# The opening of a fused layer on Trainium2: a down product, its low parts and a first tile's norm put in another order

## The chip, the cores and the metric

The kernel runs on all 8 cores of one Trainium2 chip. A core has TensorE (matrix products), VectorE, ScalarE and GpSimd (elementwise work), and SyncE, which here issues nearly all DMA transfers. In the rows these are PE (with PEld for its weight loads), DVE, ACT, POOL and SP. Each engine works through its own queue in order; engines wait for one another through semaphores. The time is the device time of the slowest core in microseconds.

## The reference

Two blocks follow each other on x of shape (2, 2048, 512), float32.

```python
# block 0: adapter with one expert per batch element, then a layer norm
hidden = gelu(x @ down_W.T + down_b)
hidden = hidden @ Wsel.T + bsel + domain_emb[idx]
y = hidden @ up_W.T + up_b + x
x0 = layernorm(y) * ln_gamma + ln_beta
# block 1: a transformer layer, gated
h = layernorm(x0) * gamma1 + beta1
Q, K, V = h @ Wq + bq, h @ Wk + bk, h @ Wv + bv      # 16 heads of 32
attn = softmax(causal(Q K^T / sqrt(32)))
x1 = x0 + (attn V) @ Wo + bo
x2 = x1 + gelu(layernorm(x1) @ W1 + b1) @ W2 + b2
out = x0 + g * (x2 - x0)
```

## The kernel before, in words

Four cores share a batch element. Each computes keys and values of all 2048 rows, and queries, attention and the MLP for its own 512. The change lies in the function `project`, some 150 us long, which does block 0, the second norm and the projections to Q, K, V. The stages behind it (attention, MLP) are not touched.

`project` goes through four windows m of 512 rows, each of four tiles t of 128 rows. Every float32 operand of a product is split in two parts, hi (rounded to the fp32r type) and lo (the rest), and `product3` (L55) issues three matmuls for each step k: hi x hi, hi x lo, lo x hi. So each operand needs a pass for hi and a subtraction for lo before TensorE may use it.

The steps of a window are these. `down(m)` (L1108): the transposed rows xt times the down weights, 12 matmuls, into `ps_mid`. `gelu(m)` (L644) on ScalarE writes hid and its hi part, `hidden_low(m)` (L851) on VectorE the lo part. `expert(m)` (L1123), `domain_hi` (L653) and `domain_low` (L857) follow in the same manner. `up(m, t)` (L1145; `first_up`, L1133, for window 0) gives the rows y of a tile. Then come the two norms: `measure(m, t, ln)` (L868) on VectorE for mean and variance, `inverse(m, t, ln)` (L514) on GpSimd for 1/sqrt, and with ln = 1 also the shift, `centre` (L883) and `norm` (L891) on VectorE for x0, `normalise(m, t)` (L682) on ScalarE for nrm. `transposes(m, t)` (L1154) turns nrm on TensorE, `affine(m, t)` (L689) on ScalarE applies gamma and beta and writes ht_hi, `h_lo(m, t)` (L527) on GpSimd writes ht_lo. `main(unit)` (L1188) is one 128x512 product for values ("v", per tile) or keys or queries ("k", "q", per 128 columns), 12 matmuls. VectorE empties the banks for values (`value`, L925) and writes the lo part of keys (`low`, L915); ScalarE writes the hi part (`high`, L662).

The order of the work is written out by hand, one list per engine: GpSimd from L563, ScalarE from L703, VectorE from L970, TensorE from L1233, SyncE from L378. There is no planner. A table, `turn0` (L195), says in which order the eight measurements of a window stand, and the semaphore counts are worked out from it.

In the opening, VectorE splits the down weights and window 0's xt, then the up weights `wup` (L835 to L840) and the expert weights `wexp` (L842 to L849). GpSimd gathers the expert weights by an indirect DMA (L502), and prepares `up_b` (L506 to L511). SyncE waits for `stage_split` 2, the end of wup's split, before it loads the key weights into the same staging space (L390), and the value bias and window 1's rows stand behind that; it waits for `xt_split` 2 before it loads window 2's xt (L394). The next window's xt has its hi part from ScalarE (`xt_high`, L637) and its lo part from GpSimd (`xt_low`, L540), four steps of 128x512. The value weights have their hi part from ScalarE in one pass (L658), lo from GpSimd for step 0 and from VectorE for steps 1 to 3.

`keep_busy(n)` (L1228) issues n small 128x128 float32 products of the identity on TensorE; each stands as two instructions in the trace. TensorE's list begins with keep_busy(20), down(0), keep_busy(8), expert(0), keep_busy(6), first_up, keep_busy(6), transposes(0, 0), down(1), transposes(0, 1), main((0, "v", 0)), expert(1).

## Time and profile before

| | before |
|---|---|
| median of 3 runs | 475.16 us (472.71 to 475.51) |
| profiled execution, its own time | 472.46 us |
| its span on the slowest core (core 0) | 470.7 us |
| spans of the 8 cores | 462.2 to 470.7 us |
| TensorE busy | 438.1 us (93%) |
| VectorE busy | 285.9 us (61%) |
| GpSimd busy | 231.4 us (49%) |
| ScalarE busy | 209.4 us (44%) |
| mean granted clock of core 0 | 0.982 |

The busy shares are averages over the whole program; the first 60 us look different from the rest. All times inside the trace count from the span's start on core 0. A timeline row gives start, duration, engine, source line, operation, tiles and shapes, the number of instructions merged, and in brackets how long the engine had been idle and what released it. Matmuls are pipelined: a matmul of 512 columns that shows 0.39 us is followed by the next after 0.23 us.

### The profile page before, as it was taken

To read this page: it belongs to the slowest core of one execution; us is meant where nothing else is said; L and a number is where in the kernel's file an instruction comes from. 1 tells how busy PE (TensorE), PEld (TensorE's weight loads), DVE (VectorE), ACT (ScalarE), POOL (GpSimd) and SP (SyncE) were. 2 spreads that over 40 slices of the span, in tenths; PEclk is the share of its full clock that TensorE was granted. 3 is DMA by queue.
4 is the path that set the end of the run, shared out by engine and by line. 5 is a ranking of instruction groups with operands and counts; after the bars stand their busy time and mean duration, and the time that the engine had idled before them with its cause. 6 is when DMAs were issued, how large, how long until landed. Compare 5 with 4: busy or idle time off the path is not lost. (4 is left out here: it accounts for less than half of the span.)

```text
span 470.7 us, 7967 instructions; the slowest of 8 cores (462.2 to 470.7 us)
## 1 busy us (share of the span) xinstructions
PE 438.1 (93%) x2990; PEld 323.6 (69%) x2990; DVE 285.9 (61%) x551; ACT 209.4 (44%) x399; POOL 231.4 (49%) x302
## 2 busy tenths in 40 slices
PE   8788989999979997899999999999999889999996
PEld 7656867887858885544654565566678768888884
DVE  4589977949633885577586755556204577733533
ACT  3348358194654640344354438536642462332210
POOL 1299887959752220165134805736612566545500
PEclk9899999999999999799999999999999899999999
DMA  6991267271299689813348266004005234321003
GB/s 164 325 289 41 87 173 173 76 203 47 80 183 186 166 202 248 182 25 68 70 101 191 69 136 143 16 3 113 4 1 143 86 98 109 106 72 42 0 1 91
DMA packets 36042, 53.12 MB, mean 113 GB/s; under 512 B 3344, under 2 KB 13712, under 8 KB 36000
## 3 DMA queue, kind: packets, MB, share of 16 engines
q1 hardware_dynamic: 35648, 52.22, 43.3%
q8 instruction: 24, 0.39, 0.3%
q10 hardware_dynamic: 322, 0.31, 0.2%
q14 instruction: 16, 0.13, 0.1%
q0 software_dynamic: 32, 0.07, 0.0%
HBM read 39.68 MB, written 12.19 MB: 110 GB/s over the span
## 5 line engine op out<-in xcount | busy, mean ns | idle before, releaser
L1596 ACT ACTIVATE probs<-ps_s 128x512 f32<-128x512 f32 (+9 forms) x172 | 76.5, 510 | 99.3 <-PE ps_s L1734 95.0
L1723 PEld LDWEIGHTS ps_s<-q_stack,k_stack 98*128 98x128 f32 x288 | 47.3, 191 | 26.1 <-ACT probs L1596 20.4
L1723 PE MATMUL ps_s<-q_stack,k_stack 98*128 98x256 f32 (+15 forms) x288 | 64.2, 316 | 0.4 <-ACT probs L1596 0.4
L1631 DVE TENSOR_REDUCE mpart<-ps_m 128x1 f32<-128x512 f32 x72 | 47.6, 688 | 25.7 <-PE ps_m L109 25.6
L1953 POOL TENSOR_TENSOR w_lo<-w_stage,w_hi 128x512 fp32r<-128x512 f32 x28 | 42.3, 1535 | 31.6 <-ACT w_hi L1978 31.6
L109 PE MATMUL ps_m<-k_stack,q_stack 96*128 96x512 f32 x120 | 53.4, 453 | 3.9 <-DVE mpart L1634 1.8
L1567 POOL TENSOR_TENSOR pair<-probs 128x480 f32<-128x480 f32 (+3 forms) x48 | 46.9, 1005 | 3.8 <-ACT probs L1596 3.8
L1634 DVE CUSTOM_DVE_ANT_0 junk_b<-ps_m,mask_keys 128x512 bf16<-128x512 f32 x48 | 32.4, 690 | 25.1 <-PE ps_m L109 24.4
L1751 PE MATMUL ps_o<-probs,v_all 128*32 128x256 f32 (+15 forms) x576 | 44.2, 379 | 1.1 <-ACT o_sb L1583 1.1
L1563 POOL COPY pair<-probs 128x128 f32<-128x128 f32 x12 | 3.5, 291 | 76.4 <-ACT probs L1596 52.8
L109 PEld LDWEIGHTS ps_m<-k_stack,q_stack 96*128 96x128 f32 x120 | 22.8, 192 | 22.7 <-DVE mpart L1631 13.8
L2077 DVE CAST act_hi<-act_f 128x512 fp32r<-128x512 f32 x16 | 8.3, 519 | 40.5 <-ACT act_f L2013 40.5
L2013 ACT ACTIVATE act_f<-ps_h,col_c 128x512 f32<-128x512 f32 x16 | 11.0, 685 | 48.0 <-PE ps_h L59 48.0
L57 PE MATMUL ps_main<-ht_hi,wk_hi 128*128 128x512 f32 x64 | 26.4, 412 | 3.2 <-POOL ht_lo L529 3.2
L686 ACT ACTIVATE nrm<-xn,shift_a,rstd_a 128x512 f32<-128x512 f32 x16 | 13.0, 810 | 34.8 <-POOL shift_a L525 34.8
L529 POOL TENSOR_TENSOR ht_lo<-htf,ht_hi 128x512 fp32r<-128x512 f32 x16 | 21.0, 1311 | 12.0 <-ACT ht_hi L701 12.0
L57 PE MATMUL ps_main<-wv_hi,ht_hi 128*128 128x512 f32 x64 | 25.8, 403 | 1.0 <-POOL ht_lo L529 1.0
L59 PE MATMUL ps_main<-ht_hi,wk_lo 128*128 128x512 f32 x64 | 25.7, 402 | 0.0
L58 PE MATMUL ps_main<-ht_lo,wk_hi 128*128 128x512 f32 x64 | 25.7, 402 | 0.0
L57 PE MATMUL ps_acc<-w_hi,act_hi 128*128 128x512 f32 x64 | 25.0, 391 | 0.5 <-DVE act_lo L2079 0.5
L59 PE MATMUL ps_main<-wv_hi,ht_lo 128*128 128x512 f32 x64 | 25.3, 395 | 0.0
L58 PE MATMUL ps_main<-wv_lo,ht_hi 128*128 128x512 f32 x64 | 25.2, 394 | 0.0
(253 smaller groups left out, 1050.5 us busy)
## 6 DMA issues: line engine op xcount, KB each, us to landing
k_stack<-k_scratch SPq DMA_DIRECT2D x48, 256.0 KB, 5.4
k_scratch<-qk_out SPq DMA_DIRECT2D x16, 512.0 KB, 7.0
w_stage<-in_w SPq DMA_DIRECT2D x28, 256.0 KB, 3.1
xn<-in_x SPq DMA_DIRECT2D x4, 1024.0 KB, 9.9
xtf<-in_xt SPq DMA_DIRECT2D x3, 1024.0 KB, 7.2
q_stack<-q_scratch SPq DMA_DIRECT2D x9, 256.0 KB, 7.5
q_scratch<-qk_out SPq DMA_DIRECT2D x3, 512.0 KB, 10.2
xtf<-in_xt SPq DMA_DIRECT2D x4, 256.0 KB, 5.8
```

What stands on the lines that cost most here:

```text
L57: pe.matmul(out, left[0], right[0], start=start, stop=False)
L58: pe.matmul(out, left[0], right[1], start=False, stop=False)
L59: return pe.matmul(out, left[1], right[0], start=False, stop=stop)
L109: return pe.matmul(ps, q_stack[0:KROWS, h, q * P:(q + 1) * P], k_stack[0:KROWS, c, h, :], start=True, stop=True)
L529: pool.tensor_tensor(hts[m % 2][1][:, :, tile_of(t)], in_parts(htf[t % 2][:, :]), hts[m % 2][0][:, :, tile_of(t)].bitcast(F32), ALU.subtra ...
L1567: pool.tensor_tensor(pair[:, h, offset(n):end], first[:, h, offset(n):end], second[:, h, offset(n):end], ALU.add).then_inc(pair_added, 1)
L1596: nc.scalar.activation(probs[n % PROBS][:, h:h + together, off:end], scored.rearrange("p (h t) -> p h t", h=together), ACT.Exp, scale=SCAL ...
L1631: nc.vector.tensor_reduce(out, ps[:, :], AX.X, ALU.max).then_inc(unit_free, 1)
L1634: nc.vector.tensor_tensor_reduce(junk[:, i % RING, :], ps[:, :], mask[:, :], 1.0, LOWEST, ALU.add, ALU.max, out).then_inc(unit_free, 1)
L1723: mm = pe.matmul(ps_s[s % SCORE_BANKS][:, at:at + end - off], ks[g % 2][0:MROWS, k // CT, h, k % CT * P:(k % CT + 1) * P], qs[g % 3][0:MRO ...
L1751: mm = pe.matmul(ps_o[h * DH:(h + 1) * DH, off:end], v_all[:, k, g * P + h * DH:g * P + (h + 1) * DH], probs[n % PROBS][:, h, off:end], st ...
L1953: pool.tensor_tensor(halves(n)[1], staged(n), halves(n)[0].bitcast(F32), ALU.subtract).then_inc(w_split, 1)
```

## The change

Nothing that is computed changes; the work is ordered and divided differently.

- VectorE: wup's split moves from before the expert weights to behind `hidden_low(0)`. Tile 0's norm and second measurement come ahead of tile 1's first. VectorE takes steps 2 and 3 of window 1's xt_lo (`next_low`) and steps 2 and 3 of the value weights' hi part (`values_high`), with a cast. Key splits, hidden_low, domain_low and evacuations are interleaved differently up to the end of window 1.
- GpSimd: the subtraction for `up_b` waits for `hid_split` 1. Of window 1's xt_lo it does steps 0 and 1 only. The shift is one instruction in place of two, everywhere. The order up to xt_low(2, .) differs; `h_lo(0, t)` and the inverses change places.
- ScalarE: `normalise(0, 0)` comes ahead of `values_high`, which is half as wide; gelu(1), domain_hi(1), gelu(2), domain_hi(2) stand elsewhere.
- TensorE: down(1) comes right behind first_up, with transposes(0, 0) after its second step; keep_busy(6) ahead of it is gone and keep_busy(20) stands behind it. transposes(0, 2) and (0, 3) go into the middle of value products 1 and 2. down(2) goes behind key product 2, expert(2) behind key product 3, and up(2, 0), up(2, 1) behind value product (1, 0). The first value product waits for its weights step by step.
- SyncE waits for VectorE's half of xt_lo as well before it loads window 2's xt.

```diff
-    turn0 = {tile: i for i, tile in enumerate([(0, 0), (1, 0), (0, 1), (2, 0), (1, 1), (3, 0), (2, 1), (3, 1)])}
+    tile_turns = [[(0, 0), (1, 0), (0, 1), (2, 0), (1, 1), (3, 0), (2, 1), (3, 1)]] * WINDOWS
+    tile_turns[0] = [(t, ln) for t in range(TT) for ln in range(2)]
...
             sp.wait_ge(xt_split, 2)
+            sp.wait_ge(xt_half_split, KD)
             load_xt(2)
...
-            pool.wait_ge(expert_loaded, 16)
+            pool.wait_ge(hid_split, 1)
             pool.tensor_tensor(up_b[SHARE:P, :], row[SHARE:P, R_UP_B, :], up_b[SHARE:P, :].bitcast(F32),
...
-                    pool.tensor_tensor(shift[:, t:t + 1], mean_var[:, 1, t, 0:1], rstd[:, 1, t:t + 1], ALU.mult)\
-                        .then_inc(shift_done, 1)
-                    pool.wait_ge(shift_done, 2 * (TT * m + t) + 1)
-                    pool.tensor_scalar(shift[:, t:t + 1], shift[:, t:t + 1], -1.0, None, ALU.mult).then_inc(shift_done, 1)
+                    pool.tensor_scalar(shift[:, t:t + 1], mean_var[:, 1, t, 0:1], rstd[:, 1, t:t + 1], -1.0,
+                                       ALU.mult, ALU.mult).then_inc(shift_done, 1)
...
+            inverse(0, 0, 0)
             xt_low(1, 0)
             xt_low(1, 1)
-            inverse(0, 0, 0)
-            xt_low(1, 2)
+            inverse(0, 0, 1)
             inverse(0, 1, 0)
-            xt_low(1, 3)
-            inverse(0, 0, 1)
-            inverse(0, 2, 0)
             values_low(0)
             inverse(0, 1, 1)
+            h_lo(0, 0)
+            inverse(0, 2, 0)
+            h_lo(0, 1)
+            inverse(0, 2, 1)
             inverse(0, 3, 0)
-            h_lo(0, 0)
-            inverse(0, 2, 1)
-            h_lo(0, 1)
             inverse(0, 3, 1)
+            h_lo(0, 2)
+            inverse(1, 0, 0)
             keys_low(0)
-            h_lo(0, 2)
+            h_lo(0, 3)
+            inverse(1, 1, 0)
             keys_low(1)
-            h_lo(0, 3)
-            inverse(1, 0, 0)
             xt_low(2, 0)
-            inverse(1, 1, 0)
...
             domain_hi(0)
             xt_high(1)
+            normalise(0, 0)
             values_high()
-            normalise(0, 0)
             affine(0, 0)
+            gelu(1)
             normalise(0, 1)
-            gelu(1)
             affine(0, 1)
+            domain_hi(1)
             normalise(0, 2)
-            domain_hi(1)
...
-            gelu(2)
             affine(1, 0)
             normalise(1, 2)
             high((0, "k", 2))
+            gelu(2)
             affine(1, 1)
-            domain_hi(2)
             normalise(1, 3)
             high((0, "k", 3))
+            domain_hi(2)
             affine(1, 2)
...
+            def next_low(k):
+                dve.wait_ge(xt_hi, KD + 1 + k // 2)
+                dve.wait_ge(down_done, 1)
+                ins = nc.vector.tensor_tensor(xts[1][:, k, :], xtf[:, k, :], xts[0][:, k, :].bitcast(F32), ALU.subtract)
+                if k == KD - 1:
+                    ins.then_inc(xt_half_split, 1)
+
+            def values_high(k):
+                dve.wait_ge(w_loaded[1], 16)
+                nc.vector.tensor_copy(wv_split[0][:, k, :], wv_stage[:, k, :]).then_inc(wv_rest_split, 1)
...
             first_up()
-            keep_busy(6)
-            transposes(0, 0)
-            down(1)
+            down(1, lambda k: transposes(0, 0) if k == 1 else None)
+            keep_busy(20)
             transposes(0, 1)
             main((0, "v", 0))
             expert(1)
-            transposes(0, 2)
-            main((0, "v", 1))
-            transposes(0, 3)
+            main((0, "v", 1), lambda k: transposes(0, 2) if k == 1 else None)
             up(1, 0)
             up(1, 1)
-            main((0, "v", 2))
+            main((0, "v", 2), lambda k: transposes(0, 3) if k == 1 else None)
...
             main((0, "k", 1))
-            down(2)
             transposes(1, 0)
             main((0, "k", 2))
+            down(2)
             transposes(1, 1)
+            main((0, "k", 3))
             expert(2)
-            main((0, "k", 3))
             transposes(1, 2)

+            main((1, "v", 0))
             up(2, 0)
             up(2, 1)
-            main((1, "v", 0))
```

VectorE's list for window 0 and the beginning of window 1 becomes: hidden_low(0), wup's split, domain_low(0), measure(0,0,0), centre(0,0), norm(0,0), measure(0,0,1), next_low(2), next_low(3), measure(0,1,0), centre(0,1), values_high(2), values_high(3), norm(0,1), measure(0,1,1), values_low(1), measure(0,2,0), values_low(2), centre(0,2), values_low(3), hidden_low(1), norm(0,2), measure(0,2,1), measure(0,3,0), centre(0,3), domain_low(1), norm(0,3), measure(0,3,1), keys_high(0), keys_high(1), value 0, residual(1,0), measure(1,0,0), centre(1,0), keys_high(2), keys_high(3), value 1, residual(1,1), measure(1,1,0), norm(1,0), keys_low(2), keys_low(3), centre(1,1), and on as before with small exchanges.

## Rows read from the trace of the kernel before

**Rows 1.** The cores: span and mean granted clock of each.

```profile
core 0: 470.7 us, clock 0.982
...
core 3: 462.2 us, clock 0.993
```

**Rows 2.** Windows of core 0: stretch, length, busy time by engine, clock, DMA.

```profile
17.00:18.00 1.00, 1.00 (x3) 0.80 (x4) 0.00 (x0) 0.00 (x0) 0.00 (x0) 0.57 1.01 340
30.00:40.00 10.00, 6.17 (x30) 4.59 (x29) 9.86 (x20) 6.95 (x14) 8.93 (x18) 1.00 0.63 172
50.00:60.00 10.00, 10.00 (x45) 8.12 (x45) 9.55 (x19) 1.51 (x2) 9.34 (x15) 1.00 0.05 20
```

**Rows 3.** Timeline of TensorE: start, duration, line, operation, count, idle before.

```profile
16.93 0.58 PE L57 MATMUL ps_mid<-hid_hi,wexp_hi 128*128 128x512 f32 x1 [1.89 <-DVE hid_lo L854]
...
28.64 1.50 PE L1231 MATMUL ps_tr<-ident 128*128 128x128 f32 x12
32.30 0.66 PE L1160 MATMUL ps_main<-ident,nrm 128*128 128x128 f32 x4 [2.16 <-ACT nrm L686]
...
38.08 0.50 PE L57 MATMUL ps_main<-wv_hi,ht_hi 128*128 128x512 f32 x1 [1.03 <-POOL ht_lo L529]
...
45.39 0.66 PE L1160 MATMUL ps_main<-ident,nrm 128*128 128x128 f32 x4 [0.31 <-ACT nrm L686]
...
55.18 0.39 PE L57 MATMUL ps_main<-ht_hi,wk_hi 128*128 128x512 f32 x1
...
62.41 0.50 PE L57 MATMUL ps_mid<-xt_hi,wdown_hi 128*128 128x512 f32 x1 [1.61 <-POOL xt_lo L543]
...
73.61 0.50 PE L57 MATMUL ps_up<-wup_hi,dom_hi 128*128 128x512 f32 x1 [0.64 <-DVE dom_lo L859]
...
92.16 0.48 PE L57 MATMUL ps_mid<-xt_hi,wdown_hi 128*128 128x512 f32 x1
```

**Rows 4.** Timeline of VectorE, the opening.

```profile
14.24 1.35 DVE L843 SCALAR_TENSOR_TENSOR wexp_f<-wexp_g,idf,wexp_f 128x128 f32<-128x128 f32 x1
...
16.10 0.69 DVE L854 TENSOR_TENSOR hid_lo<-hid,hid_hi 128x512 fp32r<-128x512 f32 x1
...
22.63 0.70 DVE L879 BATCH_NORM_STATS2 stats_a<-ps_main 128x6 f32<-128x512 f32 x1 [2.70 <-PE ps_main L1140]
...
39.31 2.50 DVE L908 CAST wk_hi<-v_all 128x512 fp32r<-128x512 f32 x4
...
43.27 3.36 DVE L912 TENSOR_TENSOR wk_lo<-v_all,wk_hi 128x512 fp32r<-128x512 f32 x2
46.55 0.68 DVE L933 TENSOR_TENSOR v_all<-ps_main,row_a 128x512 f32<-128x512 f32 x1
...
52.37 0.74 DVE L897 SCALAR_TENSOR_TENSOR xn<-xn,rstd_a,row_a 128x512 f32<-128x512 f32 x1
```

**Rows 5.** Timeline of GpSimd, the opening and the third window's low parts.

```profile
14.01 1.44 POOL L510 TENSOR_TENSOR up_b_rows<-row_a,up_b_rows 64x512 fp32r<-64x512 f32 x1
22.66 2.54 POOL L543 TENSOR_TENSOR xt_lo<-xtf,xt_hi 128x512 fp32r<-128x512 f32 x2 [7.21 <-issue]
...
29.49 0.66 POOL L517 TENSOR_SCALAR veps_a<-mean_var_a 128x1 f32<-128x1 f32 x1
...
43.10 1.29 POOL L560 TENSOR_TENSOR wk_lo<-v_all,wk_hi 128x512 fp32r<-128x512 f32 x1
...
48.42 1.30 POOL L529 TENSOR_TENSOR ht_lo<-htf,ht_hi 128x512 fp32r<-128x512 f32 x1 [0.63 <-ACT ht_hi L701]
...
60.65 1.71 POOL L543 TENSOR_TENSOR xt_lo<-xtf,xt_hi 128x512 fp32r<-128x512 f32 x1
...
89.67 1.30 POOL L543 TENSOR_TENSOR xt_lo<-xtf,xt_hi 128x512 fp32r<-128x512 f32 x1
```

**Rows 6.** Timeline of ScalarE: high parts of the second and fourth window's transposed rows.

```profile
21.46 2.01 ACT L642 ACTIVATE xt_hi<-xtf 128x1024 fp32r<-128x1024 f32 x2 [2.32 <-DMA xtf<-in_xt]
...
76.01 1.99 ACT L642 ACTIVATE xt_hi<-xtf 128x1024 fp32r<-128x1024 f32 x2
```

More of the change, by code:

```diff
@@ L193, in looks_after, with norm_turn @@
         return range(len(looks) * i // slots, len(looks) * (i + 1) // slots)
-    turn0 = {tile: i for i, tile in enumerate([(0, 0), (1, 0), (0, 1), (2, 0), (1, 1), (3, 0), (2, 1), (3, 1)])}
+    tile_turns = [[(0, 0), (1, 0), (0, 1), (2, 0), (1, 1), (3, 0), (2, 1), (3, 1)]] * WINDOWS
+    tile_turns[0] = [(t, ln) for t in range(TT) for ln in range(2)]
+    def norm_turn(m, t, ln):
+        return 2 * TT * m + tile_turns[m].index((t, ln))
     def tile_of(t):
@@ L659, in values_high @@
                 act.wait_ge(w_loaded[1], 16)
[L660 removed]
+                k = slice(0, KD // 2)
+                nc.scalar.activation(wv_split[0][:, k, :], wv_stage[:, k, :], ACT.Copy).then_inc(w_hi, 1)
             def high(unit):
@@ L833, in _ @@
             assert steps[0] == PREP, steps[0]
-            wup4 = [w[:, :].rearrange("p (k n) -> p k n", k=KD) for w in wup]
-            dve.wait_ge(up_loaded, 16)
-            nc.vector.tensor_copy(wup4[0], stage[:, :, A:2 * A]).then_inc(stage_split, 1)
-            dve.wait_ge(stage_split, 1)
-            nc.vector.tensor_tensor(wup4[1], stage[:, :, A:2 * A], wup4[0].bitcast(F32), ALU.subtract)\
-              .then_inc(stage_split, 1)
             dve.wait_ge(expert_loaded, 16)
@@ L970, in _ @@
             hidden_low(0)
+            wup4 = [w[:, :].rearrange("p (k n) -> p k n", k=KD) for w in wup]
+            dve.wait_ge(up_loaded, 16)
+            nc.vector.tensor_copy(wup4[0], stage[:, :, A:2 * A]).then_inc(stage_split, 1)
+            dve.wait_ge(stage_split, 1)
+            nc.vector.tensor_tensor(wup4[1], stage[:, :, A:2 * A], wup4[0].bitcast(F32), ALU.subtract)\
+              .then_inc(stage_split, 1)
             domain_low(0)
@@ L973, in _ @@
             centre(0, 0)
+            norm(0, 0)
+            measure(0, 0, 1)
+            next_low(2)
+            next_low(3)
             measure(0, 1, 0)
-            norm(0, 0)
             centre(0, 1)
-            measure(0, 0, 1)
+            values_high(2)
+            values_high(3)
+            norm(0, 1)
+            measure(0, 1, 1)
+            values_low(1)
             measure(0, 2, 0)
-            values_low(1)
-            norm(0, 1)
+            values_low(2)
             centre(0, 2)
-            measure(0, 1, 1)
+            values_low(3)
+            hidden_low(1)
+            norm(0, 2)
+            measure(0, 2, 1)
             measure(0, 3, 0)
-            values_low(2)
-            norm(0, 2)
             centre(0, 3)
-            values_low(3)
-            measure(0, 2, 1)
+            domain_low(1)
             norm(0, 3)
-            hidden_low(1)
             measure(0, 3, 1)
-            for k in range(KD):
-                keys_high(k)
+            keys_high(0)
+            keys_high(1)
             value((0, "v", 0))
-            domain_low(1)
-            keys_low(2)
-            keys_low(3)
-            value((0, "v", 1))
             residual(1, 0)
@@ L1002, in _ @@
             centre(1, 0)
+            keys_high(2)
+            keys_high(3)
+            value((0, "v", 1))
             residual(1, 1)
             measure(1, 1, 0)
-            value((0, "v", 2))
             norm(1, 0)
+            keys_low(2)
+            keys_low(3)
             centre(1, 1)
             measure(1, 0, 1)
+            value((0, "v", 2))
             residual(1, 2)
@@ L1018, in _ @@
             centre(1, 3)
+            low((0, "k", 0))
             measure(1, 2, 1)
-            low((0, "k", 0))
             norm(1, 3)
+            low((0, "k", 1))
             measure(1, 3, 1)
-            low((0, "k", 1))
+            low((0, "k", 2))
             hidden_low(2)
-            low((0, "k", 2))
+            low((0, "k", 3))
             domain_low(2)
-            low((0, "k", 3))
             residual(2, 0)
@@ L1107, in _, with down @@
         def _(pe):
-            def down(m):
+            def down(m, between=None):
                 if m:
                     pe.wait_ge(xt_split, m + 1)
+                if m == 1:
+                    pe.wait_ge(xt_half_split, KD)
                 if m:
@@ L1120, in down @@
                                     k == 0, k == KD - 1)
-                last.then_inc(down_done, 1)
+                    if k == KD - 1:
+                        last.then_inc(down_done, 1)
+                    if between is not None:
+                        between(k)
             def expert(m):
@@ L1220, in main @@
                 for k in range(KD):
+                    if unit == (0, "v", 0) and k:
+                        pe.wait_ge(wv_rest_split, KD // 2 + k)
                     last = product3(pe, ps[:, columns_of(unit)], [z[:, k, :] for z in left], [z[:, k, :] for z in right],
```

18 lines of the change are left out of this document (9 added, 9 removed).

## The prediction

> **What bounds the kernel now.** I read the cores first. Core 0 is the slowest and core 3, with the same program, is 8.5 us shorter at a clock higher by 0.011 [rows 1]: what TensorE is granted moves a core by several microseconds, more than I expect of any single edit here. Then I read the windows. From 50 to 60 us TensorE is busy throughout, but from 30 to 40 us only 6.17 us, while VectorE has 9.86 and GpSimd 8.93 [rows 2]. So the opening hangs on the two elementwise engines, and what follows hangs on TensorE. The timeline of TensorE names the gaps: 1.89 us for the low part of the hidden rows, 2.16 and 0.31 for normalised rows, 1.03 for the first ht_lo, 1.61 for the third window's xt_lo, 0.64 for dom_lo [rows 3]. They add up to 7.6 us, the most that filling every gap can return. After the 1.89 the clock fell: 0.57 of full speed in the stretch 17 to 18 [rows 2], the lower of the two levels (1.2 GHz) for part of it.
>
> **Part 1: wup's split behind hidden_low, up_b's subtraction behind hid_split.** Before, VectorE's 128x128 product for wexp took 1.35 us, while GpSimd subtracted up_b from 14.01 to 15.45 [rows 4, 5]; the cast and subtraction after it ended at 16.10. That 128x128 operation began before GpSimd was done and ended just behind it: an operation that needs some 0.3 us by its size waited. Now VectorE reaches it when wup's split formerly began, 1.4 us earlier, and alone, so all three end near 13.7. ScalarE's high part ends at 14.6, so hid_lo (0.69 us) runs 14.65 to 15.35 and expert(0) starts near 15.4 in place of 16.93: 1.5 us, and the gap shrinks to about 0.3. What is pushed back: wup's split and GpSimd's 1.44 us now both start at 15.35. If they do not disturb each other, wup is ready at 16.6; if VectorE waits for GpSimd, at 17.5. domain_low stands behind it and would otherwise run at 17.2. I take the late value, so dom_lo ends at 18.3 and first_up starts at 18.4, against some 20.6 before: 2.2 us on core 0, which includes its low clock, and about 1 on a core whose clock held. SP waits for the same split before it loads the key weights, and the value bias and the second rows are queued behind; their first reader is the cast at 39.31, which had no wait before it [rows 4]. The issue moves by some 3 us to 17.5 and then has over 20 us until that reader, so I cost it at nothing; its upper bound is those 3 us, and it would stand as a wait at that cast.
>
> **Part 2: tile 0's norm undisturbed, low parts on two engines.** Its statistics start at 20.2 in place of 22.63 [rows 4]. Before, the second inverse waited behind GpSimd's four xt_lo and began at 29.49; shift, ScalarE's pass and the transposes followed by 32.30: 2.8 us [rows 3, 5]. Now GpSimd does two, which can't start before the high part: the transfer of the second window is not moved, ScalarE starts at 21.46 [rows 6], the first half is there at 22.5, and two take 2.54 [rows 5], so 25.1. VectorE's two need 1.4 us alone and up to 3.4 as the key weights' pair did [rows 4]; they end between 25.5 and 27. I take 26.5, near first_up's end at 26.4 (18.4 + 8.0), so down(1) starts at 26.5. The inverse, one small GpSimd operation shorter, gives nrm at 27.4; two of down's four steps reach 27.9, so the transposes placed there wait for nothing. down(1) ends at 29.7. keep_busy(20) is 40 of the pieces of which 12 took 1.50 [rows 3]: 4.9 us, to 34.6. Tile 1's nrm is there at 32.4 and ht_lo(0,0) at 32.6, so this filler itself ends last: some 1.9 us of filler lie on the path. transposes(0,1) end at 34.9, and the first value product starts there: **3.2 us before 38.08**.
>
> A row and a rule about pairs of engines. GpSimd's wk_lo ran 43.10 to 44.39, and VectorE's two, issued at 43.27, took 3.36 together, 1.7 each, where 0.69 is the time of such an operation [rows 4, 5]. The Trainium skill, SBUF — State Buffer, section "Who interferes with whom", has it that VectorE's operations with two SBUF inputs contend with GpSimd's reads, and that the loser of this lock fully blocks. The rows agree. By that rule the late ends above hold; without it the opening would be up to 1 us earlier.
>
> **Part 3: does it last to the keys?** A tile costs 3.7 us from the end of its transposes (46.05) to its ht_lo (49.72) [rows 3, 5]. Tile 1: 34.9 + 3.5 = 38.4. Its product's first half is done at 39.8, and transposes(0,2) wait for nrm until 40.3, as ScalarE has domain_hi and GpSimd the ht_lo ahead of it. By the same steps value product 2 starts at 44.4 (h_lo(0,2) now stands behind the inverse of (0,3,1)), transposes(0,3) end at 46.2, value product 3 starts at 49.8, and TensorE would be at keys' product 0 at 53.5. It needs keys_low(3) from VectorE. Before, that ended at 46.63. Now it stands behind what ran from 46.55 to the end of norm at 53.11, less one value evacuation: 6.0 us [rows 4]. VectorE also gained two xt_lo (1.4 to 3.4) and two wv_hi (by the casts of wk, 2.50 for four, 1.25 for two [rows 4]): 2.6 to 4.7, taken as 3.6. It starts 2.4 earlier. 46.6 + 6.0 + 3.6 - 2.4 = 53.8. So **1.4 us of the 3.2 are left at 55.18** [rows 3]; the rest is given back to VectorE and to ht_lo. The value weights' split on three places is covered: ScalarE's half ends at 28.3, and VectorE's last at 34.5, before step 3 at 36.7. The shift in one operation saves 0.3 us a tile of GpSimd, off the path. The waits per k of the first value product cost nothing I can see.
>
> **Part 4: the third window's down product.** It waited 1.61 us for xt_lo, which ended at 62.36 [rows 3, 5]. It now stands behind key product 2, which TensorE ends near 62.7, and xt_lo, held by later statistics, ends near 63: 0.3 of wait is left of 1.61. But gelu(2) now stands behind ScalarE's affine(1,0), the pass for (1,2) and the copy of k2, and so ends near 69.1 instead of 66.8; expert(2) waits some 0.9 us, up(2,0) 0.4 after its new place behind value product (1,0). Gaps here: 1.6 us against 2.25. TensorE is 2.2 us early at the end of up(2,1), but VectorE's fourth window starts at up(2,0), at 74.2 in place of 73.61. The next gate is down(3) at 92.16: its last xt_lo ended at 90.97 [rows 3, 5], so 1.2 us of slack. That chain is GpSimd's, from ScalarE's high part at 76.01 [rows 6], which comes some 0.5 earlier. So down(3) can be 1.5 us early by GpSimd and 2.2 by TensorE. Behind it the order is unchanged and TensorE sets the pace.
>
> **Sum.** 1.5 to 2.2 us; as I took contended durations throughout I take 2.0. The profiled execution took 472.46 (470.7 of span, 1.76 around it), below the median of 475.16. 472.46 - 2.0 = 470.5 for a profile like it, and 475.16 - 2.0 = **473.2** for the median. What a measurement can tell from no change is about 1%, 4.75 us.
>
> **Rivals.**
> *The opening pays in full.* If VectorE's pairs don't block and the keys' split keeps up, the 3.2 us stay, 2.25 us of gaps go, and the new waits (0.5 + 0.5 + 0.3) come off: about 4.2, so 471.0; a core that keeps its clock in the opening would add part of a microsecond. For it: VectorE's load is my softest term. Against it: 9.55 busy of 10 in 50 to 60 [rows 2].
> *It is swallowed.* Filler and VectorE give it all back by 55.18, or the clock falls once elsewhere (a fall costs 1 to 2 us): 475.2.
> *Slower: the fourth window starts late.* gelu(2) and domain_hi(2) stand behind work that waits for VectorE and GpSimd. If VectorE does not start earlier and pays 4.7, norm(1,2) is over 2 us late, gelu(2) ends near 71.5, up(2,0) starts at 76.5 and down(3) at 93.9: 1.7 later, 477 with the clock's answer to the new gap. It decides once up(2,0) starts later than 73.61 + 1.19 = 74.8.
> *It does not do what it says:* tile 0's transposes wait behind down(1) for xt_lo as before, because VectorE's two come at 27 or later. Then the first value product starts at 35.5, not 34.9; this is inside the forecast.
>
> **How the numbers follow.** Forecast (0.5 to 3.5 faster) 0.55; in full, 3.5 to 6 faster, 0.25, of which a good half is over 4.75, and some of the forecast's own spread in clock; swallowed 0.10; slower 0.10. Range: from 469.5, for the full case with a better clock, to 476.5, for the swallowed one with one more fall. Faster by over 1% 0.18, within 0.78, slower 0.04.
>
> **What would show it.** expert(0) at 15.4, first_up near 18.4, first value product near 35, key product 0 near 53.8, no wait over 0.5 us before down(2), down(3) near 90.5. Wrong if the first value product starts after 37, if key product 0 starts before 52.5 or after 55.5, or if up(2,0) starts after 74.8.

## The result, and the profile after

The changed kernel took 471.82 us in the median (467.79 to 477.4, 19 runs), the kernel before 474.96 (469.22 to 479.6, 19 runs), and the ratio, which leaves disturbed runs out, is **0.9941 of before, 95% interval 0.9913 to 0.997**, some 2.8 us faster. The forecast was 2.0 us. In a second set of runs (e10) it was 0.9916 (0.9854 to 0.9979).

The cores of the changed kernel, span and mean granted clock:

```profile
core 0: 465.7 us, clock 0.994
core 1: 463.4 us, clock 0.994
...
core 6: 472.7 us, clock 0.976
core 7: 470.3 us, clock 0.996
```

The slowest core had a low clock from 110 us on (0.96 to 150 us, 0.87 to 200, 0.96 to 250), behind the change, so its whole span tells little about the edit. I read when each step starts, on all eight cores, and take core 1, whose clock held up to 150 us, for single rows. TensorE there, start, duration, operation, idle before:

```profile
15.08 0.47 PE L57 MATMUL ps_mid<-hid_hi,wexp_hi 128*128 128x512 f32 x1 [0.45 <-DVE hid_lo L850]
17.67 0.50 PE L57 MATMUL ps_main<-wup_hi,dom_hi 128*128 128x512 f32 x1 [0.32 <-DVE dom_lo L855]
26.40 0.47 PE L57 MATMUL ps_mid<-xt_hi,wdown_hi 128*128 128x512 f32 x1 [0.47 <-issue]
...
34.71 0.48 PE L57 MATMUL ps_main<-wv_hi,ht_hi 128*128 128x512 f32 x1
...
40.65 0.66 PE L1186 MATMUL ps_main<-ident,nrm 128*128 128x128 f32 x4 [0.40 <-ACT nrm L689]
...
45.42 0.50 PE L57 MATMUL ps_main<-wv_hi,ht_hi 128*128 128x512 f32 x1 [0.86 <-POOL ht_lo L533]
...
51.47 0.50 PE L57 MATMUL ps_main<-wv_hi,ht_hi 128*128 128x512 f32 x1 [1.62 <-POOL ht_lo L533]
...
55.30 0.39 PE L57 MATMUL ps_main<-ht_hi,wk_hi 128*128 128x512 f32 x1
...
63.93 0.44 PE L57 MATMUL ps_mid<-xt_hi,wdown_hi 128*128 128x512 f32 x1
...
74.22 0.49 PE L57 MATMUL ps_up<-wup_hi,dom_hi 128*128 128x512 f32 x1
...
90.34 0.48 PE L57 MATMUL ps_mid<-xt_hi,wdown_hi 128*128 128x512 f32 x1
```

Set beside [rows 3]: expert(0) at 15.08 (16.93 before), the first value product at 34.71 (38.08), but key product 0 at 55.30 (55.18). **The opening's 3.4 us are gone by the keys.** Two waits for ht_lo, 0.86 and 1.62 us, and one of 0.40 us for a normalised row took most of them; the kernel before waited 0.31 us in that stretch. On all eight cores of the changed kernel key product 0 stands 20.6 us behind the first value product; before it was 17.1 to 17.4 (18.6 on cores 4 and 6). Then down(2) waits for nothing (1.61 before) and down(3) starts at 90.34 (92.16): 1.8 us, all from the second window. These two cores flatter the change a little, since core 0 of before lost clock ahead of 28 us (0.88). In the medians below the gain is 2.9 us at the first value product, 0.3 at key product 0 and 0.8 to 1.3 at down(3) and up(3,0). The ratio says 2.8 us (1.4 to 4.1 by its interval); what of it lies behind up(3,0) I did not follow.

The medians of the eight cores' starts, in us, with the experiments (told below) to be read from one table. "v0" and "k0" are value and key product 0 of window 0, "k0 to down(3)" is given as the range over the cores. A calm core, below, is one whose clock held and whose first steps started early:

| kernel | v0 | k0 | down(3) | up(3,0) | k0 to down(3) |
|---|---|---|---|---|---|
| before | 38.4 | 56.4 | 93.4 | 106.2 | 36.9 to 37.2 |
| changed | 35.5 | 56.1 | 92.6 | 105.4 | 35.0 to 38.4 |
| changed, again (e10) | 35.5 | 56.1 | 92.2 | 104.9 | 35.0 to 39.1 |
| e1 domain first | 35.7 | 56.3 | 92.0 | 104.8 | 34.9 to 37.1 |
| e2 opening only | 35.6 | 56.2 | 95.8 | 108.5 | 38.3 to 40.7 |
| e3 short filler | 34.3 | 55.0 | 91.3 | 104.0 | 35.0 to 39.3 |
| e4 wup first | 36.9 | 57.5 | 93.1 | 105.8 | 35.0 to 38.3 |
| e5 GpSimd's four | 38.2 | 58.8 | 95.9 | 108.6 | 35.0 to 38.5 |
| e6 early transposes | 35.6 | 54.5 | 91.2 | 103.9 | 35.8 to 38.0 |
| e7 store first | 35.2 | 55.8 | 90.8 | 103.5 | 34.9 to 35.1 |
| e8 combined | 34.2 | 55.2 | 89.9 | 102.7 | 34.2 to 35.0 |
| e9 all four | 35.1 | 54.2 | 90.0 | 102.7 | 35.8 |
| e11 ScalarE's values | 35.9 | 56.5 | 92.4 | 105.2 | 35.0 to 37.6 |
| e12 second window only | 38.8 | 55.9 | 90.4 | 103.1 | 34.2 to 35.2 |

The change has one wait that was not there before. On cores 0, 3, 4, 6 and 7 ScalarE's copy of key product 3 waited 0.2 to 2.0 us for a DMA; on 1, 2 and 5 it did not. ScalarE on core 0:

```profile
72.62 0.82 ACT L689 ACTIVATE nrm<-xn,shift_a,rstd_a 128x512 f32<-128x512 f32 x1 [0.21 <-POOL shift_a L528]
75.45 0.69 ACT L682 ACTIVATE qk_out<-ps_main,col_a 128x512 fp32r<-128x512 f32 x1 [2.01 <-DMA k_scratch<-qk_out]
76.04 0.68 ACT L658 ACTIVATE dom_hi<-ps_mid,bexp 128x512 fp32r<-128x512 f32 x1
```

and TensorE on the same core, at the end of that chain:

```profile
77.64 0.51 PE L57 MATMUL ps_up<-wup_hi,dom_hi 128*128 128x512 f32 x1 [1.91 <-DVE dom_lo L855]
```

Key product 3 goes out through the buffer of key product 0 (three buffers in turn), so it waits until that one is stored. SyncE issues this store behind the load of the fourth window's xt, and the load behind xt_lo of the third. On core 0 SyncE issued

```profile
65.25 0.38 SPq L377 DMA_DIRECT2D xtf<-in_xt  x1
65.74 3.02 SPq L426 DMA_DIRECT2D k_scratch<-qk_out  x2
```

in place of 62.45 and 64.45 before. Counted from key product 0, the store is issued no later than before (9.1 and 9.3 us behind it). What changed is that the load now stands 0.5 us ahead of the store and not 2.0, and that the copy which needs the buffer comes 16.7 us behind key product 0 and not 18.2. domain_hi(2), which the change puts behind the copy, waits with it, and up(2,0) with domain_hi.

The second thing that changed is the clock. Core 7 before, by windows (stretch, length, busy time by engine, clock, DMA):

```profile
14.00:28.00 14.00, 13.72 (x59) 10.18 (x59) 6.24 (x13) 4.41 (x6) 5.55 (x7) 0.90 0.98 316
28.00:42.00 14.00, 8.51 (x41) 6.98 (x40) 12.59 (x24) 7.91 (x15) 12.42 (x23) 0.88 0.61 207
```

and after:

```profile
14.00:28.00 14.00, 12.33 (x57) 8.47 (x56) 10.54 (x16) 3.87 (x5) 6.68 (x9) 1.00 0.99 315
28.00:42.00 14.00, 13.52 (x81) 10.98 (x80) 12.06 (x22) 9.15 (x17) 10.28 (x17) 1.00 0.52 170
```

TensorE is busy 13.52 of 14 us, 4.6 of them with filler, where it was busy 8.51. Every core of before fell to the lower level (1.2 GHz) once or twice between 14 and 42 us; no core of the changed kernel did, in either profile. (Of the kernels below with the same opening, one core in e1 and two in e6 fell between 14 and 28 us, ahead of the filler.) Over the runs that the ratios compare, the mean granted clock of the eight cores was 0.992 for the changed kernel, and 0.986 to 0.988 for the kernel before on the chips of the experiments.

### The profile page after: what moved, and what is told of

The parts are those of the page before. It is cut to its first block and busy times, and to the rows that moved or that the text cites. A ratio compares the mean times of both kernels' runs of the same rounds, so it can differ in the third digit from the quotient of the medians.

```text
span 472.7 us, 8013 instructions; the slowest of 8 cores (462.9 to 472.7 us)
## 1 busy us (share of the span) xinstructions
PE 443.5 (94%) x3018; PEld 325.9 (69%) x3018; DVE 286.7 (61%) x555; ACT 208.6 (44%) x399; POOL 226.8 (48%) x284
## 5 line engine op out<-in xcount | busy, mean ns | idle before, releaser
L1747 PEld LDWEIGHTS ps_s<-q_stack,k_stack 98*128 98x128 f32 x288 | 48.5, 195 | 26.0 <-ACT probs L1620 19.8
L1747 PE MATMUL ps_s<-q_stack,k_stack 98*128 98x256 f32 (+15 forms) x288 | 65.6, 321 | 0.4 <-ACT probs L1620 0.4
L109 PE MATMUL ps_m<-k_stack,q_stack 96*128 96x512 f32 x120 | 55.7, 473 | 3.7 <-DVE mpart L1658 1.7
L109 PEld LDWEIGHTS ps_m<-k_stack,q_stack 96*128 96x128 f32 x120 | 23.9, 202 | 23.8 <-DVE mpart L1655 14.6
```

Source lines behind the costliest of these rows:

```text
L109: return pe.matmul(ps, q_stack[0:KROWS, h, q * P:(q + 1) * P], k_stack[0:KROWS, c, h, :], start=True, stop=True)
L1747: mm = pe.matmul(ps_s[s % SCORE_BANKS][:, at:at + end - off], ks[g % 2][0:MROWS, k // CT, h, k % CT * P:(k % CT + 1) * P], qs[g % 3][0:MRO ...
```

## The experiments

Starts come from one profiled run of each, on eight cores; ratios from timed runs against before on the same chip. A ratio here is uncertain by some 0.5%, so the starts decide more than it does. The diffs are against the changed kernel, except for e12.

**e2 and e12: which half of the change gives the time?** e2 keeps the opening and takes the second window's order back:

```diff
-            transposes(1, 0)
-            main((0, "k", 2))
-            down(2)
+            down(2)
+            transposes(1, 0)
+            main((0, "k", 2))
             transposes(1, 1)
-            main((0, "k", 3))
-            expert(2)
+            expert(2)
+            main((0, "k", 3))
...
-            main((1, "v", 0))
             up(2, 0)
             up(2, 1)
+            main((1, "v", 0))
```

with gelu(2), domain_hi(2), hidden_low(2) and domain_low(2) placed as before.

> The opening of the changed kernel with the second window's order of the kernel before: down(2) ahead of key product 2, expert(2) ahead of key product 3, up(2,0) ahead of value product (1,0), gelu(2) and domain_hi(2) early on ScalarE, hidden_low(2) and domain_low(2) early on VectorE. Theory A (the opening gives only 0.3 to 1 us that last, down(2)'s place gives the rest): key product 0 starts as in the changed kernel, 55.3 on an undisturbed core, down(2) waits 2 to 3 us for xt_lo, which ends near 63.8, and down(3) starts within 1 us of the kernel before (92.2 undisturbed), ratio 0.996 to 1.000. Theory B (the opening carries the gain): down(2) waits no longer than the 1.6 us of before and down(3) is 1.5 us or more sooner than before, ratio 0.994.

Measured: 478.12 us (477.19 to 486.35, four runs, no interval; before 475.49 there), too few to call it slower. down(3) came at 95.8 in the median, 2.4 **later** than before and not level with it, as theory A had it. TensorE on core 3:

```profile
64.89 0.80 PE L57 MATMUL ps_mid<-xt_hi,wdown_hi 128*128 128x512 f32 x1 [2.92 <-POOL xt_lo L547]
...
77.55 0.50 PE L57 MATMUL ps_up<-wup_hi,dom_hi 128*128 128x512 f32 x1 [0.57 <-DVE dom_lo L855]
```

The wait for xt_lo grew from 1.61 to 2.92 (2.91 to 2.96 on all eight cores). The new opening hands the third window's low parts over later, so alone it costs these 1.3 us. The clock adds to it: on cores 0, 4 and 5 it held and down(3) came 38.3 us behind key product 0; on the other five it fell to 0.79 to 0.89 in the stretch 56 to 72 us, behind the wait, and there it came 39.7 to 40.7 us behind.

e12 is the converse: the kernel before with the second window's order of the changed one.

> The kernel before with the second window's order of the changed kernel alone: down(2) behind key product 2, expert(2) behind key product 3, up(2, 0) and up(2, 1) behind value product (1, 0), gelu(2), domain_hi(2), hidden_low(2), domain_low(2) placed as in the changed kernel; the opening is that of the kernel before. Theory A (by the time of key product 0 the opening's gain is gone, and the reordering gives what is left): key product 0 starts at 55.1 to 55.2 undisturbed as in the kernel before, down(2) near 63.9 without a wait since xt_lo ends at 62.4, down(3) 35 us behind key product 0 where the store does not hold ScalarE and 36.5 or more where it does; the store is asked for earlier than in the changed kernel (xt_lo ends 1.5 us sooner), so fewer cores wait. Median of down(3) 91.5 to 92.5 (before 93.4, changed 92.2 to 92.6); granted clock between 14 and 42 us falls on nearly every core as before; ratio to before 0.993 to 0.998. Theory B (the opening is needed for it): down(2), expert(2) or up(2, 0) wait 1 us or more, key product 0 to down(3) is 36.5 or more on every core, ratio 0.998 to 1.003.

Measured: key product 0 at 55.9 in the median (53.8 to 54.9 on the calmest three cores), no wait at down(2), down(3) 34.2 to 35.2 us behind key product 0 where before it was 36.9 to 37.2, down(3) at 90.4 and up(3,0) at 103.1, **3.0 us sooner than before and 1.8 to 2.2 sooner than the changed kernel** (each in one profile). One core waited for the store, 0.7 us. So the second window's reordering gives 2.0 to 2.7 us, and does not need the new opening: A, though down(3) came over 1 us sooner than A had it. TensorE on core 7:

```profile
53.84 0.40 PE L57 MATMUL ps_main<-ht_hi,wk_hi 128*128 128x512 f32 x1
...
88.08 0.48 PE L57 MATMUL ps_mid<-xt_hi,wdown_hi 128*128 128x512 f32 x1
```

The device time shows no gain, 0.9994 (0.995 to 1.0037), 474.01 against 474.48 us, though its interval leaves room for 2.4 us. The mean span of all eight cores, over the runs that the ratio compares, does: 464.07 against 466.66 us, 2.6 us less. For the changed kernel in e10 the same measure gives 465.46 against 467.56, 2.1 us less.

So what is the opening worth? Its mean clock is the better one, 0.992, where e12 has 0.988 and before 0.987. But in the profile of before the falls between 14 and 42 us (mean of the eight cores 0.94 up to 28 and 0.88 behind it) make up 0.005 of the mean clock, the whole difference, and they lie ahead of key product 0, whose median the change moved by 0.3 us. Core 7 of e12 is the one core with the old opening whose clock held from 14 to 42 us: its first value product starts at 36.74, 2.0 us behind core 1 of the changed kernel and not 3.4, and its key product 0 at 53.84, 1.0 us **sooner** than on the calmest core of the changed kernel (54.81). So the new opening keeps the clock, but its chain from first_up to the keys is longer (36.8 us on that calmest core, 34.4 on core 7), and by key product 0 the two are about even. That it gives device time at all is not shown.

**e1 and e7: is the store the new wait?** e1 takes domain_hi(2) and domain_low(2) out from behind the copy:

```diff
             normalise(1, 3)
+            domain_hi(2)
             high((0, "k", 3))
-            domain_hi(2)
             affine(1, 2)
...
+            domain_low(2)
             low((0, "k", 3))
-            domain_low(2)
```

> One exchange against the changed kernel: domain_hi(2) goes ahead of ScalarE's copy of key product 3, and domain_low(2) ahead of VectorE's low part of it. Theory A (a new wait): key product 3's copy waits for the store of key product 0 out of the same buffer, which stands on SP behind the load of the fourth window's xt; domain_hi(2), put behind that copy by the change, waits with it, and up(2,0) with domain_hi. Then the wait of 1.9 us ahead of up(2,0), seen on core 0 of the changed kernel, is gone on every core, up(2,0) starts 18.9 to 19.1 us behind key product 0 on all cores (now 18.9 on cores 1, 2, 5 and 20.0 to 21.0 on the others), and the median core is at down(3) 1 to 2 us sooner; device time 1 to 2 us below the changed kernel, ratio to before near 0.991. Theory B (the cores differ because of their clock, the store has no part): the wait stays on some cores, and the time is that of the changed kernel, ratio 0.994.

Measured: key product 0 to up(2,0) is 18.9 us on all eight cores, the wait there is gone. down(3) came only 0.6 us sooner in the median, and four cores (0, 3, 5, 6) still had it late: ScalarE still waited 1.5 to 2.2 us ahead of the copy, and affine(1, 2) and the fourth window's high part behind it. Ratio 0.999 (0.9941 to 1.0039). A holds for up(2,0); its 1 to 2 us at down(3) do not. e7 takes away what makes the copy wait:

```diff
+                if n == 0:
+                    store((n, "k", 0))
                 if n + 3 <= LAST:
                     sp.wait_ge(xt_split, n + 3)
                     stand_alone(sp, passed)
                     load_xt(n + 3)
...
-                store((n, "k", 0))
+                if n:
+                    store((n, "k", 0))
```

> One exchange on SyncE against the changed kernel: the store of key product 0 is issued ahead of the load of the fourth window's xt, not behind it. In the trace so far, ScalarE's copy of key product 3 waited 2.0 to 2.2 us for that store on some cores, 0 on others, and down(3) stands 36.4 to 38.4 us behind key product 0 on those and 35.0 on the others. Theory A (that store is the new wait): no core waits there, up(2,0) starts 18.9 us behind key product 0 on all cores and down(3) 34.9 to 35.3 behind it, the median core is 1.5 to 2 us sooner at down(3) than in the changed kernel (92.6, now near 91); device time near 0.989 to 0.992 of before. Theory B (the transfer is slow whatever its place, as the cores of a pair share a memory): some cores still wait 1 us or more, down(3) stays apart by core.

Measured: ScalarE waits for no store on any core, and down(3) stands 34.9 to 35.1 us behind key product 0 on all eight. The store is issued 7.9 us behind key product 0, where it was 9.1. SyncE on core 0:

```profile
63.08 0.57 SPq L426 DMA_DIRECT2D k_scratch<-qk_out  x1
63.82 0.53 SPq L377 DMA_DIRECT2D xtf<-in_xt  x1
```

down(3) at 90.8 in the median, 1.8 us sooner than in the changed kernel. **Shown: the order of SyncE's queue made the new wait.** e12 says more of it: its copy stood still earlier (16.1 us behind key product 0) and its store was issued at 9.3, but with the load 2.0 us ahead of it, and seven of eight cores did not wait. This points to the load right ahead of the store rather than to the moment of issue, but it is argued, not shown. The ratio, 0.9977 (0.9923 to 1.0032), can't tell it from nothing or from the changed kernel.

**e6: what holds key product 0?**

```diff
-            main((0, "v", 2), lambda k: transposes(0, 3) if k == 1 else None)
+            transposes(0, 3)
+            main((0, "v", 2))
```

on top of e1's edit.

> As the kernel with domain_hi(2) and domain_low(2) ahead of key product 3's copies, and transposes(0, 3) ahead of value product 2 and not in its middle. There TensorE waits 0.86 us for ht_lo of tile 2 and then 1.6 us for that of tile 3. Theory A (the place of these transposes is what holds value product 3): the transposes fit in the first of these waits, value product 3 and key product 0 start 1.3 to 1.7 us sooner (53.6 to 54.0 for 55.3 undisturbed), but down(2) still starts near 63.8, since GpSimd's xt_lo ends there: the time is that of the kernel compared with, within 0.3 us at down(3). Theory B (GpSimd follows too): down(2) and down(3) are 1 us or more sooner as well, ratio 0.990 to 0.993.

Measured, TensorE on core 2, whose value product 2 starts at 45.05:

```profile
44.63 0.65 PE L1186 MATMUL ps_main<-ident,nrm 128*128 128x128 f32 x4 [0.46 <-ACT nrm L689]
...
49.43 0.50 PE L57 MATMUL ps_main<-wv_hi,ht_hi 128*128 128x512 f32 x1 [0.41 <-POOL ht_lo L533]
```

The transposes fit into a wait, value product 3 waits 0.41 us and not 1.62, key product 0 starts at 53.0 to 53.3 on calm cores (55.0 to 55.3) and 1.8 sooner in the median (e1). Most of it lasts: down(2) waited 0.6 us, and down(3) on calm cores came at 88.8 to 89.1 against 90.0 to 90.2 in e1. My theory A (GpSimd's xt_lo ends at 63.8 whatever happens) fell; it moved with the rest, as B has it, but for 0.8 us more between key product 0 and down(3). VectorE's key splits, which I had named as the bound, were not: 1.8 us were to be had ahead of them. 471.88 us, four runs, no interval.

**e3 and e8, e9: the filler, and the edits together.**

```diff
-            keep_busy(20)
+            keep_busy(6)
             transposes(0, 1)
```

> keep_busy(20) ahead of transposes(0, 1) becomes keep_busy(6), all else as in the changed kernel. Theory A (the filler lies on the path): tile 1's normalised rows are there at 33.2 and ht_lo of tile 0 at 33.6 on an undisturbed core, so the first value product starts 1.0 us sooner (33.7 for 34.7), and key product 0 about 1 us sooner; ratio 0.991 to 0.994. Theory B (the filler earns its place through the clock): TensorE is idle for 2.5 to 3 us ahead of transposes(0, 1), the granted clock falls to the lower level (1.2 GHz) on most cores between 30 and 40 us, as it did in the kernel before on cores 1, 2, 3, 5, 7, the first value products take twice as long for some 3 us, and the value product 1 starts no sooner than in the changed kernel; ratio 0.994 to 0.998.

Measured: the first value product 1.3 us sooner in the median (33.3 to 33.6 on the calmest cores), key product 0 1.2 us sooner. The filler lies on the path, as A says. The clock fell on two of eight cores (0 and 4) between 28 and 42 us where none fell with keep_busy(20), so B has a part; a third, core 6, fell ahead of the filler. TensorE and then the window, core 0:

```profile
33.22 0.66 PE L1186 MATMUL ps_main<-ident,nrm 128*128 128x128 f32 x4 [1.87 <-ACT nrm L689]
```
```profile
28.00:42.00 14.00, 12.05 (x56) 9.72 (x57) 11.98 (x23) 9.29 (x19) 9.15 (x14) 0.88 0.49 173
```

Ratio 0.9945 (0.9896 to 0.9993): it can't be told from the changed kernel's. The shorter filler pays 1.2 us where the clock holds. Where it doesn't, on cores 0 and 4, key product 0 comes 21.4 us behind the first value product and not 20.6, so 0.8 us of it go back.

e8 has e1's and e7's edits and keep_busy(6); e9 e6's as well.

> The changed kernel with three small edits: the store of key product 0 ahead of the load of the fourth window's xt, domain_hi(2) and domain_low(2) ahead of key product 3's copies, and keep_busy(6) in place of keep_busy(20) ahead of transposes(0, 1). If the store was the new wait and the filler lay on the path (1.1 to 1.3 us at key product 0), the two add: down(3) at 89 on an undisturbed core and near 90 on the median one (changed kernel: 92.6 median), the first attention product of project near 142 (changed kernel 144.5 median); device time 3 us below the changed kernel, ratio to before 0.986 to 0.990. If they do not add, down(3) is near 91 and the ratio 0.990 to 0.994.

> All four edits on the changed kernel: the store of key product 0 ahead of the load of the fourth window's xt, domain_hi(2) and domain_low(2) ahead of key product 3's copies, keep_busy(6) in place of keep_busy(20), transposes(0, 3) ahead of value product 2. Measured so far at down(3) on the least disturbed core: changed kernel 89.8 to 90.3, store first 89.9, transposes early 88.8, filler and store and domain 88.7. If the gains add, key product 0 starts near 52.0 to 52.5 and down(3) near 87.5 on such a core, 88.7 median (changed 92.6), and the ratio to before is 0.984 to 0.988. If GpSimd's low parts of the third window hold it, down(2) waits over 1 us and down(3) stays near 88.7 (89.9 median), ratio 0.988 to 0.991.

Measured: e8 **0.9884 (0.9844 to 0.9923)**, 470.4 against 475.57 us, down(3) at 88.7 on the calmest core and 89.9 in the median. e9 0.9866 (0.9784 to 0.9947), 472.61 against 476.95 us, key product 0 at 52.3 on calm cores but down(3) at 88.0 there and 90.0 in the median: four of its cores fell in clock between 14 and 42 us, and down(2) waited 0.6 us for xt_lo on all eight. Both beat the kernel before; their intervals overlap the changed kernel's, so that they beat it is likely, not shown. That the fourth edit adds to e8 is not shown either.

**e4, e5, e11: the opening's parts one by one.** e4 puts wup's split ahead of the expert weights again, and lets GpSimd's subtraction wait for expert_loaded.

> Part 1 undone: wup's split ahead of the expert weights again and GpSimd's subtraction for up_b behind the gather of the expert weights, all else as in the changed kernel. Theory A (this part gives 1 us, and the later chain keeps it): the 128x128 product for wexp takes 1.35 us again beside GpSimd's subtraction, expert(0) starts at 16.5 to 16.9 in place of 15.1 to 16.1, and the first value product 0.5 to 1 us later than in the changed kernel (35.5 for 34.7 undisturbed). Theory B (nothing lasts, as the second window's xt sets the pace): expert(0) starts later by over 0.7 us but down(1) and the first value product within 0.3 us of the changed kernel. Either way the device time moves by under 1 us: ratio 0.994 to 0.997.

Measured: expert(0) at 16.2 to 18.7 in place of 15.1 to 16.7, v0 1.3 later in the median (0.6 on core 1, 35.27 and 34.71), key product 0 likewise (55.87 and 55.30): A. Part of the median is the clock: TensorE waited 1.5 to 3.2 us ahead of expert(0), and on cores 0, 2, 5 and 6 the clock of the stretch 14 to 28 us was 0.88, where it fell on no core of the changed kernel. Ratio 0.9998 (0.9948 to 1.0048). VectorE and then GpSimd on its core 1:

```profile
14.55 1.23 DVE L851 TENSOR_TENSOR wexp_lo<-wexp_f,wexp_hi 128x128 fp32r<-128x128 f32 x1
```
```profile
14.34 1.30 POOL L516 TENSOR_TENSOR up_b_rows<-row_a,up_b_rows 64x512 fp32r<-64x512 f32 x1
```

It is another 128x128 operation than in [rows 4] that meets GpSimd, and it too takes four times the 0.29 us that it has in the timeline of before, and ends 0.1 us behind it.

e5 gives GpSimd all four xt_lo again:

```diff
-            next_low(2)
-            next_low(3)
...
             xt_low(1, 1)
+            xt_low(1, 2)
+            xt_low(1, 3)
```

> The low parts of the second window's xt back on GpSimd alone (steps 0 to 3 in one row between the two inverses of tile 0), VectorE's next_low gone, all else as in the changed kernel. Theory A (two engines pay): GpSimd's four take until 27.7, the second inverse follows, tile 0's normalised rows are at ScalarE at 29.8 in place of 27.1, down(1) starts 1.3 us later and its transposes wait 1.5 us; the first value product starts 1.9 to 2.7 us later (36.6 to 37.4 for 34.7 undisturbed), VectorE is 1.5 us to 2.3 us less loaded. Key product 0 1 to 2 us later; ratio to before 0.995 to 1.000. Theory B (VectorE's load is what counts by then): the first value product is later, but key product 0 is not, within 0.4 us.

Measured: GpSimd's four take 5.01 us (22.98 to 27.99 on core 0), v0 2.7 later than in the changed kernel in the median (on cores 0 to 3 alone as well), as A has it, key product 0 2.7 and down(3) 3.2, more than A had: nothing is given back. Ratio 0.9995 (0.994 to 1.005). This part is needed once tile 0's second norm stands behind the low parts.

e11 gives ScalarE the value weights' high parts alone.

> The value weights' high parts on ScalarE alone again (one pass over all four steps, 1.91 us for 1.04), VectorE's two casts gone, all else as in the changed kernel. Theory A (this part of the change gives nothing): ScalarE's delay of 0.9 us reaches tile 1's normalised rows, which keep_busy(20) covers up to 34.3, so the first value product starts within 0.2 us of the changed kernel (34.7 undisturbed for up0 at 17.7), key product 0 within 0.3 us; VectorE is 1.3 us freer. Theory B (it is needed): the first value product or value product 1 starts 0.5 us or more later, and key product 0 with it. The device time can't tell these apart: ratio 0.991 to 0.998.

Measured: where first_up starts at 17.89, the first value product starts at 34.76, and the calmest key product 0 at 55.32 (55.30): on that core A, this part gives nothing that lasts. But the medians of both starts are 0.4 us later than in the changed kernel, just short of the 0.5 of B, so a gain of that size is not ruled out. Core 1, where first_up starts at 17.83 but the first value product at 36.40, fits neither theory; its down(1) waited 1.03 us for xt_lo, and the rest of its delay stays open. Ratio 0.9932 (0.9864 to 1.0).

**e10: the changed kernel again.**

> The changed kernel once more, on the same chip as the others of this call, for a comparison on equal terms: ratio to before 0.991 to 0.997 as measured. In the theory of the new wait, key product 0 to down(3) is 34.9 to 35.1 us on cores where ScalarE's copy of key product 3 finds its buffer stored, and 36.4 or more on those where it waits for the store, with a wait of 1 to 3 us ahead of that copy on just these cores; the set of cores can differ from the profile of before. If the set is the same (1, 2 and 5 free), the place of the core in the chip is the cause.

Measured: 0.9916 (0.9854 to 0.9979). Cores 1, 4, 5 and 6 waited for the store, 1.0 to 2.8 us. Core 2 waited 2.3 us in the same place, which its profile puts down to TensorE's product. Key product 0 to down(3) is 36.1 to 39.1 us on these five and 35.0 to 35.1 on cores 0, 3 and 7. The set differs from the first profile's, so it isn't the place of the core. Why the store lands late on some cores stays open. The wait has a price of its own behind it: on cores 1, 2 and 6, and on core 0 of the first profile, the clock of the stretch 72 to 86 us was 0.88, and these are the cores at 38.4 to 39.1.

## Why the prediction was right or wrong

The time came out as forecast: 0.9959 said, 0.9941 (0.9913 to 0.997) measured, and the gain passes down(3) on a calm core at 1.8 us where 1.5 to 2.2 were forecast. It did not get there by the forecast's steps: two errors of 1.5 us cancel, and that the sum fits is luck. Two of the prediction's own signs of being wrong came on five of the eight cores: key product 0 after 55.5 (median 56.1) and up(2,0) after 74.8.

*Part 1* held. expert(0) at 15.08 (15.4 forecast), first_up at 17.67 (18.4) on core 1. wup's subtraction did wait for GpSimd: 1.65 us for 0.69.

*Part 2* held: down(1) at 26.40 (26.5), v0 at 34.71 (34.9), VectorE's two xt_lo 2.29 us (1.4 to 3.4), the filler 1 to 1.4 us too long (1.9).

```profile
14.85 0.42 DVE L982 CAST wup_hi<-v_all 128x512 fp32r<-128x512 f32 x1
15.30 1.65 DVE L984 TENSOR_TENSOR wup_lo<-v_all,wup_hi 128x512 fp32r<-128x512 f32 x1
...
24.01 2.29 DVE L899 TENSOR_TENSOR xt_lo<-xtf,xt_hi 128x512 fp32r<-128x512 f32 x2
...
49.61 2.36 DVE L921 TENSOR_TENSOR wk_lo<-v_all,wk_hi 128x512 fp32r<-128x512 f32 x2
```

(VectorE, core 1 of the changed kernel.)

*Part 3* failed. "1.4 us of the 3.2 are left at 55.18": none were. The bound was named wrongly: keys_low ended at 51.97, last row above, not at 53.8. I had priced VectorE's added work at 3.6 us where it took 3.0 (2.29 for the two xt_lo, 0.75 for the two casts), and had let the key pair take 3.36 us again where it took 2.36. What held TensorE was ht_lo of tiles 2 and 3. I had both in the working, at 44.4 and 49.8, and they came at 45.42 and 51.47: GpSimd's h_lo(0,2) did wait behind the inverse of (0,3,1), which in turn waited 1.82 us for VectorE, and the last ht_lo took 1.61 us beside VectorE's wk_lo. GpSimd, same core:

```profile
42.52 0.59 POOL L523 TENSOR_SCALAR veps_a<-mean_var_a 128x1 f32<-128x1 f32 x1 [1.82 <-DVE mean_var_a L877]
...
49.81 1.61 POOL L533 TENSOR_TENSOR ht_lo<-htf,ht_hi 128x512 fp32r<-128x512 f32 x1 [1.29 <-ACT ht_hi L704]
```

The step that failed is thus the chain to the last ht_lo, sized 1.7 us too short. What happened up to the keys is the rival "It is swallowed", given 0.10, though ht_lo and the filler did it and not VectorE's load; the time did not follow it, as the second window gave more than forecast. e6 shows the price of the transposes' place: 1.6 to 1.8 us at key product 0.

*Part 4* failed the other way. Forecast waits of 0.3, 0.9 and 0.4 us at down(2), expert(2) and up(2,0) do not stand in the rows of calm cores (some 0.2 us at expert(2) at most); e12 puts the reordering at 2.7 us with the old opening, e7 at 2.0 with the new. The two errors, 1.5 us too much left at the keys and some 1.5 too little behind them, cancel in the sum. Smaller slips: a tile is read as 3.7 us and counted as 3.5, and the 2.2 us at the end of up(2,1) are 2.0 by its own terms.

*What was left out.* Of SyncE's queue I priced the key weights' load alone. The store of key product 0 stands in it too, right behind a load that now waits for a later xt_lo. The rival "the fourth window starts late" named the right place and threshold (up(2,0) after 74.8; it started at 76.4 to 77.6 on five cores, on core 4 mostly because its first_up was late, on 6 and 7 in about equal parts) and the wrong cause. Its price was right in kind: those cores were at down(3) 0.3 to 3.4 us later relative to key product 0.

*The clock* I counted at part of a microsecond. That the opening would keep it on every core of two profiles I did not forecast.

VectorE's subtraction for wup took 1.65 us beside GpSimd's 1.32 and ended 0.5 us behind it; e4's 128x128 one took 1.23 beside 1.30 and ended 0.1 behind. The Trainium skill, SBUF — State Buffer, section "Who interferes with whom", has a VectorE instruction with two SBUF inputs contend with a GpSimd instruction that reads SBUF, for a pair of ports that is an exclusive lock. The trace agrees. VectorE's key pair at 49.61 took 2.36 us beside one such GpSimd instruction (49.81, above), where it took 3.36 before beside two (wk_lo at 43.10, ht_lo at 44.71).

## What to carry to other kernels

Follow a gain to the next engine that is nearly full before counting it: 3.4 us in the opening were zero 20 us later, and the experiment that kept only the opening reached down(3) 2.4 us later than before. When a step is moved behind a buffer's next use, walk back to who frees the buffer, through the DMA queue and what stands ahead of it there. And judge an edit of a microsecond by when steps start on all cores, since the slowest core's clock moves the device time by more than that.

## What the runs showed of the hardware

TensorE's granted clock fell between 14 and 42 us on all eight cores of the kernel before, on none of the changed kernel in two profiles. Between 28 and 42 us, where the filler stands, it fell on none of the 64 cores of the eight profiles with keep_busy(20) other than e5, and on 8 of 24 with keep_busy(6) (e3, e8, e9), where core 0 of e3 was idle for 1.87 us ahead of the transposes. In e5 it fell there on cores 4 and 7 in spite of keep_busy(20); down(1) had waited 2.2 and 2.3 us ahead of it. A filler that lies on the path by 1.2 us saves 0.8 us on a core where the clock would fall, so whether it pays hangs on how many cores fall. The store of 512 KB out of the same place in the program held ScalarE by 0 to 2.8 us in the changed kernel depending on the core and the run (up to 3.1 on core 1 of e5); issued ahead of the 1 MB load, it held none in e7, e8 and e9.
